# Cross attention: scores of two tiles in one slot, and six beta additions on VectorE

## The diff under test

In the slots from 2 on, TensorE does the scores of tiles s and s+1 one after the other in each even slot, and none in the odd slots, which hold the queries. Slots 0 and 1 keep one tile each. The additions of beta to tiles 0 to 5 go from GpSimd, where they stood in slots 1 to 6 behind the gathers, to VectorE, in slots 0 to 5 between the two steps that combine gathered rows. GpSimd keeps the additions for tiles 6 to 15, two a slot from slot 10 on, and waits for the six counts before its first.

```diff
             def add_beta(t):
+                if t == BETA_REST[0]:
+                    pool.wait_ge(S2["beta"], t)
                 pool.wait_ge(xn_ready, LN_BASE[2] + t + 1)
                 nc.gpsimd.tensor_tensor(x[:, t, :], x[:, t, :], rows[:, 3, :], ALU.add).then_inc(S2["beta"], 1)
 
             def beta_tiles(slot):
 
                 first, last = BETA_REST
-                if slot <= first:
-                    return range(max(slot - 1, 0), slot)
-                done = first + 2 * max(slot - 1 - last, 0)
-                return range(min(done, slot - 1), min(done + 2 * (slot > last), slot, TILES))
+                if slot <= last:
+                    return range(0)
+                return range(min(first + 2 * (slot - 1 - last), slot - 1, TILES), min(first + 2 * (slot - last), slot, TILES))
...
                 if entered:
                     combine(entered[0])
+                if s.at < BETA_REST[0]:
+                    dve.wait_ge(xn_ready, LN_BASE[2] + s.at + 1)
+                    nc.vector.tensor_tensor(x[:, s.at, :], x[:, s.at, :], rows[:, 3, :], ALU.add).then_inc(S2["beta"], 1)
                 if leaving:
                     d_stats(leaving[0])
...
             def slot2(s):
-                if tile := s.tile(0):
-                    scores(tile[0])
+                if s.at < 2:
+                    scores(s.at)
+                elif s.ring == 0 and s.tile(0):
+                    scores(s.at)
+                    scores(s.at + 1)
                 if s.is_at(0):
                     normed_T(2)
```

## The program it belongs to

```python
q, k, v = proj(LN(x), Wq, bq), proj(ctx, Wk, bk), proj(ctx, Wv, bv)     # 16 heads of 16
scores = clip(einsum('bhsd,bhtd->bhst', q, k) / 4, -50, 50)             # masked keys at -50
ctx = einsum('bhst,bhtd->bhsd', softmax(scores), v)
delta = rs * (ctx @ Wo.T + bo)
delta = (delta - mean) / sqrt(var + eps) * ln_gamma + ln_beta
x = x + delta
```

## Where the time went without the edit

| what | value |
|---|---|
| time, median of 3 runs (lowest to highest) | 392.04 us (391.04 to 392.64) |
| the profiled execution's own time | 392.65 us |
| its span on the core | 390.8 us |
| TensorE matmul (PE) busy | 372.2 us, 95% |
| VectorE (DVE) busy | 292.0 us, 75% |
| ScalarE (ACT) busy | 244.2 us, 62% |
| GpSimd (POOL) busy | 224.6 us, 57% |
| chain that ended last, by engine | PE 57%, POOL 16%, DVE 14%, issue 7% |

### Its profile

One profiled execution on the slowest core, in us unless ns is written; L12 is line 12 of the kernel. 1 busy time (PEld: TensorE's weight loads), 2 busy tenths in 40 slices (PEclk: granted clock), 3 DMA queues, 4 the chain that ended last, 5 costly groups with the idle time before them and its releaser, 6 DMA issues.

```text
span 390.8 us, 10015 instructions
## 1 busy us (share of the span) xinstructions
PE 372.2 (95%) x3258; PEld 330.4 (85%) x3258; DVE 292.0 (75%) x836; ACT 244.2 (62%) x563; POOL 224.6 (57%) x376
## 2 busy tenths in 40 slices
PE   8799999998999999999999999899999989999996
PEld 7588888887878888998999999677777779999996
DVE  5689988998988879754544499877889895775533
ACT  4666776565545442467866887767777778634550
POOL 4455567478886774603441678688887876541100
PEclk9899999999999999999999999999999999999999
DMA  7661221132322256458784532111120000010111
GB/s 245 204 189 46 74 75 48 37 106 67 97 97 88 83 187 190 130 159 272 232 275 152 176 96 68 56 55 55 55 57 3 2 3 2 2 55 29 44 40 55
DMA packets 31188, 38.14 MB, mean 98 GB/s; under 512 B 4385, under 2 KB 28322, under 8 KB 31138
## 3 DMA queue, kind: packets, MB, share of 16 engines
q1 hardware_dynamic: 28066, 29.11, 24.4%
q0 software_dynamic: 3072, 8.39, 6.4%
HBM read 24.90 MB, written 12.58 MB: 96 GB/s over the span
## 4 chain that ended last, share of the span: by engine, by line
PE 57%; POOL 16%; DVE 14%; issue 7%; DMA 2%; ACT 1%; SPq 1%; POOLq 0%; ACTq 0%; DVEq 0%
PE PS L334 10%; PE PS L336 9%; PE PS L335 9%; PE PS L2262 8%; PE PS L2280 8%; POOL xs_rows L710 3%; POOL rj L769 2%; POOL rows_early L753 2%; PE PS L2097 2%; PE PS L2000 2%; POOL wfl L482 2%; POOL sj L773 1%; SPq L516 1%; PE PS L1920 1%; DMA arena_f<-xs_rows 1%
## 5 line engine op out<-in xcount | busy, mean ns | idle before, releaser
L1101 ACT ACTIVATE arena_f<-PS,cols 128x256 f16<-128x256 f32 x64 | 26.5, 472 | 21.6 <-PE PS L2262 19.1
L334 PE MATMUL PS<-wfh,arena_r 128*128 x117 | 35.1, 300 | 1.8 <-DVE arena_r L1601 1.0
L334 PE MATMUL PS<-w0h,arena_r 128*128 128x256 f32 (+1 forms) x96 | 34.7, 362 | 0.3 <-POOL arena_r L434 0.2
L335 PE MATMUL PS<-wfl,arena_r 128*128 x117 | 33.0, 282 | 0.0
L336 PE MATMUL PS<-wfh,arena_r 128*128 x117 | 32.8, 281 | 0.0
L2262 PE MATMUL PS<-arena_r,w1h 128*128 128x256 f32 x128 | 31.2, 284 | 0.0
L335 PE MATMUL PS<-w0l,arena_r 128*128 128x256 f32 (+1 forms) x96 | 31.1, 324 | 0.0
L336 PE MATMUL PS<-w0h,arena_r 128*128 128x256 f32 (+1 forms) x96 | 31.1, 324 | 0.0
L2262 PE MATMUL PS<-arena_r,w1l 128*128 128x256 f32 x128 | 31.0, 283 | 0.0
L488 POOL TENSOR_TENSOR w1l<-raw,w1h 128x384 fp32r<-128x384 f32 (+1 forms) x14 | 12.7, 914 | 30.7 <-ACT w1h L474 30.6
L710 POOL DMA_INDIRECT xs_rows<-rows_early,posi x24 | 24.2, 1010 | 8.9 <-issue 6.7
(11 more groups left out here) (316 smaller groups left out, 1388.5 us busy)
## 6 DMA issues: line engine op xcount, KB each, us to landing
arena_f<-xs_rows SPq DMA_DIRECT2D x39, 128.0 KB, 2.5
ys_rows<-raw SPq DMA_DIRECT2D x19, 256.0 KB, 2.7
raw<-in_w_ffn SPq DMA_DIRECT2D x16, 241.0 KB, 2.6
raw<-in_w_l SPq DMA_DIRECT2D x12, 192.0 KB, 2.7
ctx_raw<-in_ctxT SPq DMA_DIRECT2D x16, 128.0 KB, 2.2
out<-arena_f SPq DMA_DIRECT2D x7, 256.0 KB, 2.1
raw<-in_w_l SPq DMA_DIRECT2D x5, 256.0 KB, 4.7
x<-in_x SPq DMA_DIRECT2D x1, 1280.0 KB, 6.3
```

Source lines behind the costliest of these rows:

```text
L334: nc.tensor.matmul(out_ap, lh, rh, start=first, stop=False)
L335: nc.tensor.matmul(out_ap, lh, rl, start=False, stop=False)
L1101: nc.scalar.activation(md16[:, g % 2, n, :], PS[:, M_H[n // 2], (n % 2) * D:(n % 2 + 1) * D], ACT.Gelu, bias=cols[:, 2 * KC + n:2 * KC + n ...
```

## Measured

About level: a run takes 0.26% less time than it did.

The kernel with the change takes 390.98 us (median of 20 runs, 389.85 to 392.56), the kernel before 391.83 us (20 runs). The ratio is 0.9974, with a 95% interval of 0.9965 to 0.9984: faster by 0.26%, 0.6 to 1.4 us. The forecast was 389.9 us, 2.1 us less than before.

The account below looks back on a forecast made before the run. GpSimd was taken to set the pace, with TensorE close behind. From 392.0 us, about 1.5 us for the moved additions and 0.6 us for paired scores, 2.1 us together, gave 389.9 us, range 387.9 to 392.1.

Parts of the forecast that it names:

- taking six additions off GpSimd: Slots 1 to 6: moving the beta additions saves 0.2 to 0.3 us a slot, about 1.5 us.
- GpSimd set the pace: Where the change acts, GpSimd's LayerNorm steps follow each other after 4.97 us, with TensorE close behind at 9.81 of 10 us.
- its 4.4 us: GpSimd's six beta additions at 0.74 us each, of which only what TensorE can follow counts.
- short waits hidden in TensorE's busy time: Slots 1 to 6: TensorE's waits for ScalarE, beyond 0.2 us shown idle per 10 us, help allow 0.2 to 0.3 us a slot.
- slots 7 to 9 stay with GpSimd and slots 10 and 11 with VectorE: Slots 7 to 9 keep GpSimd's work, VectorE at 9.62 of 10 us holds 10 and 11; no more gain there.
- the worth of the pairing: TensorE's paired scores turn between full and half arrays half as often, saving half of 1.2 us issue idle, 0.6 us.
- What was won stays won: Slots 7 to 11 keep the earlier gain, since TensorE runs on to the end; no size of its own.
- VectorE has just room: VectorE, at 8.40 of 10 us, can take one beta addition a slot, 0.55 us each, about 3.3 us.
- the rival forecast: Later transposes and queries waiting for ScalarE's copies, plus late VectorE moments: seven pairs lose 0.4 us each, 394.8 us; chance 0.10.

## Looking back

### Why the prediction was right in direction and too large

A slot below is one step of the kernel's pipeline, in which a new tile of 128 tokens enters. The forecast was 389.9 us from 392.0 us, with 1.5 us from taking six additions off GpSimd and 0.6 us from doing scores in pairs. Measured were 390.98 us from 391.83 us, a ratio of 0.9974 (0.9965 to 0.9984). The time lies in the stated range; the gain of 0.85 us is less than half of the one forecast, and "faster by over 0.5%", given 0.52, did not come about; "within 0.5%", given 0.38, did.

**The main cause of the gain is GpSimd's relief.** With the six additions on VectorE and the scores left one tile a slot, the kernel took 391.07 us against 391.84 us, a ratio of 0.9979 (0.9963 to 0.9994): 0.77 of the 0.85 us. In the traces these additions took 1.49 of the 1.75 us by which the change shortened the stretch from GpSimd's LayerNorm step of slot 1 to the feed-forward layer behind the slots. The pairing alone took 392.24 us, a ratio of 1.0011 (0.9996 to 1.0025): none of it. From its step of slot 1 to that of slot 7 GpSimd took 28.21 us before the change and 26.60 us after it.

**That GpSimd set the pace, and that only a part of its 4.4 us would count, was right,** and the size of that part too: 1.5 us was forecast for slots 1 to 6 and 1.6 us is what the trace shows there. With the additions gone, GpSimd sat idle 0.68, 1.62 and 0.94 us for VectorE's moments (the mean and variance of a tile) ahead of its steps of slots 3, 5 and 7, and VectorE's clips waited for TensorE's scores, 4.3 us in five waits (5.6 us in seven before). The kernel with the additions moved and the scores not paired gives the same picture, with TensorE busy 10.00 of 10 us. That TensorE is what holds the others then is read from these rows; no run took work off it. That the size came so close is in part luck: the rows showed 0.2 us of idle in 10 us, about 0.1 us a slot, and the rest of the 0.2 to 0.3 us was put on short waits hidden in TensorE's busy time, without a row that sizes them. Some such waits were there: weight loads of TensorE's transposes waited 2.2 us for ScalarE's normalised x before, and 0.8 us with the additions moved alone.

**That slots 7 to 9 stay with GpSimd and slots 10 and 11 with VectorE was right.** GpSimd kept 4.97 us in slots 7 and 8, and slots 10 and 11 last 5.01 and 4.99 us as before, each with a wait of 1.0 us for VectorE. With its additions of the first three deltas cut to one column, which leaves most of these out, the time fell from 390.98 to 389.65 us, and the next wait was then GpSimd's, 1.40 us for VectorE ahead of its step of slot 11.

**The step that failed is the worth of the pairing, put at 0.6 us for half of 1.2 us of issue idle.** (Issue idle is time in which the engine waited for nothing that the profile shows. The 1.2 us was that of one of two groups of these weight loads; together they had 2.2 us over the whole stage.) The idle itself went: the first weight loads of the scores waited 2.2 us for nothing but issue before the change and 0.3 us after it. The Trainium skill, page "TensorEngine Tiling (Array Packing)", section "Key Properties", says that changing the tiling mode drains TensorE. That fits these waits, 0.3 us each, but no run tells a drain from another cause of them. In place of the issue idle came waits for ScalarE, best seen between the kernel with the additions moved alone and the whole change: weight loads of the scores waited 1.8 and then 3.4 us for ScalarE's copy of the queries, and those of the queries 0.3 and then 2.7 us for its copy of x, while issue idle fell from 2.5 to 0.3 us. In this change the pairing shortened the stage by 0.26 us in the trace (71.55 against 71.81 us from slot 1 to the feed-forward product), and the times of the kernels with and without it cannot be told apart. It won 0.40 us from slot 12 on, behind the last gathers, and lost 0.14 us in slots 1 to 11. With the additions left on GpSimd it won 0.38 us from slot 12 on and lost 0.80 us ahead of it.

**"What was won stays won" failed as well.** Slots 7 to 11 last 0.26 us longer after the change, because one GpSimd slot grew from 4.97 to 5.25 us. Earlier clips in odd slots let VectorE's combining step, which reads two tensors in SBUF (the on-chip memory that the engines share), meet GpSimd's two scaling steps, which took 0.77 us instead of 0.50 us. With the pairing alone this came in three slots, at 5.24 to 5.25 us each. The pairing is not the only way to such a meeting: with the additions moved and the scores not paired, another slot grew to 5.19 us, as VectorE's multiplication by gamma took 0.90 us instead of 0.39 us beside GpSimd's addition of a delta, 0.97 us instead of 0.74 us. So slots 7 to 11 lose 0.2 to 0.3 us with the pairing and without it. With the pairing alone and VectorE's combining step moved later in those slots, the scaling steps took 0.50 us again, although that kernel was slower, 394.82 us, because the multiplication by gamma, which also has two SBUF inputs, then met a GpSimd addition and took 1.35 us instead of 0.39 us. The Trainium skill, page "SBUF — State Buffer", section "Who interferes with whom", says that a VectorE instruction with two SBUF inputs contends with a GpSimd instruction that reads SBUF, that the port pair they share is an exclusive lock, and that issue order decides who blocks. The traces agree that both kinds of operation lengthen, GpSimd's two steps by 0.25 us and VectorE's multiplication by 0.96 us; in the second case the operation recorded as starting first, at 280.36 us, was the longer one, while a gather of GpSimd's ran until 280.65 us and the addition only started behind it, so which blocked which is not settled by these rows. Another 0.3 us was lost between the last matmul and the end of the span (3.4 us against 3.1 us). It lies between GpSimd's last two semaphore instructions, 0.38 us apart instead of 0.08 us, and shows in all five kernels without the six additions on GpSimd and in none of the three with them. It goes with the moved additions; its cause stays open.

**"VectorE has just room" was only nearly right.** VectorE's additions took 0.42 us each, less than the 0.55 us forecast. Cut to one column, with the rest of beta left out for these tiles, they gave 390.07 us, a ratio of 0.9957 (0.9941 to 0.9973) to the kernel before. The trace puts their cost at 0.4 us, the medians at 0.9 us; the intervals are too wide to choose.

**What the parts add up to.** From the first clip to the last matmul the trace gives the change 1.55 us (76.66 against 75.11 us to the feed-forward product, and the same time from there), less the 0.3 us behind it: 1.25 us. The runs give 0.6 to 1.4 us. Against the forecast of 2.1 us, the pairing brought 0.26 us and not 0.6 us, the closing 0.3 us was not foreseen, and VectorE's first addition cost 0.2 us ahead of slot 1. That the rival forecast, a loss of 0.4 us a pair from waits for ScalarE's copies, did not come about is plain from the time; the waits it named did appear, but their cost was small. Where GpSimd was relieved in slots 7 to 9 as well, the pairing seems to count for more: 389.65 us with it and 390.75 us without it, 0.58 us in the traces, though the intervals of the two ratios (0.9925 to 0.9962 and 0.9954 to 0.9982) just overlap.

### What to carry to other kernels

When one engine paces a pipeline and the next stands close behind, the gain from relieving it is what the second one can follow, and it ends at the first slot in which the pacing engine has its old load again; look there for the next move. A saving on an engine that does not bind can lengthen slots, by moving another engine's operations onto those of the one that does, as the pairing alone did in three slots by 0.27 us each. Judge two edits made together one at a time: here one was the gain, and the other won 0.4 us in the last slots and lost a part or all of it in the slots that GpSimd held.

### What the runs showed of the hardware

Where VectorE operations with two SBUF inputs met GpSimd operations, one of the two or both took longer: two GpSimd scaling steps of one column 0.75 us instead of 0.50 us beside a VectorE step that kept its 0.47 us, a 128x256 VectorE multiplication 1.35 us instead of 0.39 us beside a GpSimd addition that kept its 0.74 us, and in another slot both, 0.90 us for the multiplication and 0.97 us for the addition. A GpSimd addition of one column to another took 0.20 us, against 0.74 us for 256 columns, and VectorE's took 0.15 against 0.42 us.
